# Layer norm statistics in PSUM, joined by one aggregate instruction per block, and the second spectrum product written to PSUM

## The chip, the cores and the metric

The kernel runs on the 8 cores of one Trainium2 chip. Every core computes one of the 8 images on its own, and nothing is exchanged between them. The metric is the device time in microseconds of the slowest core. The engines are TensorE (PE in the profile; PEld is its weight load), VectorE (DVE), ScalarE (ACT), GpSimd (POOL) and the DMA queues, of which SyncE (SP) issues most. All data is float32 in SBUF; what TensorE writes lands in PSUM, which has 8 banks of 512 float32 per partition.

## The reference

The input is x of 8 x 48 x 64 x 64. Four residual stages follow one another, each on a group norm of x: an attention over channels (L0), two convolution blocks (L1, L2) of the same form with different weights, and a recurrence that sweeps over rows and columns (L3). The change touches L1 and L2 only. What one of them computes:

```python
hidden = conv2d(_gn(x), w_hidden, b_hidden)               # 1x1, 48 -> 288 channels
qkv = conv2d(hidden, w_dw, b_dw, groups=288, padding='SAME')   # 3x3
q, k, v = split(qkv, 3, axis=1)                           # 96 channels each
out = irfft2(rfft2(q_patch) * rfft2(k_patch), s=(8, 8))   # 8x8 patches
out = out.reshape(B, 96, 64, 64)
mu, var = mean(out, axis=1), var(out, axis=1)             # over the 96 channels
normed = (out - mu) / sqrt(var + 1e-5) * gamma + beta
x = x + conv2d(v * normed, w_out, b_out)                  # 1x1, 96 -> 48
```

## The kernel before

The image is kept in SBUF as two halves of rows. A convolution block works through it in 8 slabs of 8 rows, 512 pixels; a slab has 4 blocks of 128 pixels, and pixels lie on the partitions from the convolution on, so the 96 channels of q, k and v lie along the free dimension. The last slab is cut in two: pieces 0 to 6 are whole slabs, pieces 7 and 8 (FIRST_HALF, SECOND_HALF) are blocks 0, 1 and blocks 2, 3 of slab 7.

One piece goes through these steps:

- SP and VectorE stage the shifted copies of the slab, and TensorE does the convolution (`conv`, L678 and L685). ScalarE empties each block with three copies (`save_qkv`, L937 to L939), and GpSimd forms the low part of q and k (`low`, L476; for the last two blocks VectorE, L1247).
- TensorE takes the spectrum (`spectrum`, L700): four products of q and k with DFT matrices, one PSUM bank each for a whole slab (`ps_f`), half banks for pieces 7 and 8.
- ScalarE copies two of the four to the SBUF tile `xs` (`save_xs`, L945). VectorE multiplies them with the two others, which it reads from PSUM (`multiply`, L1254, in place in `xs`), and adds the two products into `zsum` (`add_products`, L1260).
- TensorE transforms back (`inverse`, L709) into the bank `ps_o`, or for pieces 7 and 8 into one of the two convolution banks.
- VectorE takes the statistics of the 96 channels of every block (`stats`, L1265). This instruction gives six numbers, for even and odd elements each the count, the mean and count times variance. Five short instructions join them (`moments`, L1272 to L1278) to twice the mean and 96 times the variance. ScalarE takes the root (L949), VectorE the reciprocal and the shift (`scale_shift`, L1283, L1285), and ScalarE normalises (L955).
- GpSimd applies gamma, beta and v (L486 to L490; L492 and L494 in pieces 6 and 7). TensorE turns the result (`turn`, L719), ScalarE and VectorE split it in a high and a low part (L963, L1316), TensorE projects (`project`, L726), and VectorE adds it to the image (L1322).
- Piece 8 is normalised by VectorE alone: `centre_last` (L1292 the mean, L1295) and `gain_last` (L1303 to L1311).

Each engine has its instructions in an order written out by hand, and semaphores tie the engines. In turn `o` of the main loop VectorE does residual of slab o - 3, multiply and add of slab o - 1, staging, stats and moments of slab o - 1, split of slab o - 2, and scale_shift of slab o - 1. TensorE does project (o - 3), spectrum (o - 1), convolution of slab o with the inverse product (o - 1) before its last block, and turn (o - 2). For turn 1 ScalarE's order is the root of slab 0 ahead of the normalising of slab 0 and of the copies of slab 2. Behind the loop both have a written-out tail for the last pieces; VectorE's is

```python
low_last(l); residual(l, SLABS - 3)
stats(l, FIRST_HALF); moments(l, FIRST_HALF)
multiply(l, SECOND_HALF, 0); scale_shift(l, FIRST_HALF); multiply(l, SECOND_HALF, 1)
add_products(l, SECOND_HALF); new_stats(l, SLABS - 3)
stats(l, SECOND_HALF); moments(l, SECOND_HALF); split_yt(l, SLABS - 2)
centre_last(l); gain_last(l); split_yt(l, FIRST_HALF)
```

and TensorE's is project (slab 5), inverse (7), spectrum (8), turn (6), inverse (8), turn (7), project (6), turn (8), project (7), project (8). In the tail ScalarE does the last `save_qkv`, normalise (6), the first copy of `xs` (8), root (7), the second copy, normalise (7), and then the high parts. Behind it stands the group norm of the whole image, which the next stage waits for.

Of the kernel before, what the change touches and what calls it, by code (L numbers as in the profile page):

```python
# [15 lines left out]
ALU = mybir.AluOpType  # L16
# [42 lines left out]
def build(nc, d):  # L59
    ctx = ExitStack()  # L60
    with ctx:
# [48 lines left out]
        ln_stats = put("ln_stats", BLOCKS, 6)  # L110
        ln_gap, ln_square, ln_twice, ln_sum = put("ln_gap", BLOCKS), put("ln_square", BLOCKS), put("ln_twice", BLOCKS), put("ln_sum", BLOCKS)
# [122 lines left out]
        def inverse_out(i):  # L234
            return ps_o if i < FIRST_HALF else ps_qkv[i - FIRST_HALF]

# [329 lines left out]
        def _(pe):  # L566
# [121 lines left out]
            def spectrum(l, i):  # L688
# [5 lines left out]
                wait(pe, prod_done, 2 * (earlier(i) + l * PIECES + 1))  # L694
                if l == 0 and i == 0:
                    pe.wait_ge(dft_rounded, 1)
# [144 lines left out]
        def _(act):  # L841
# [105 lines left out]
            def root(l, i):  # L947
                act.wait_ge(ln_var, i + l * PIECES + 1)
                act.activation(ln_std[:, blocks_of(i)], ln_sum[:, blocks_of(i)], ACT.Sqrt, bias=eps[:, :], scale=1.0 / CQ).then_inc(ln_root, 1)  # L949
# [93 lines left out]
        def _(dve):  # L1043
# [205 lines left out]
            def multiply(l, i, j):  # L1249
# [4 lines left out]
                dve.tensor_tensor(at, at, spectrum_out(i, 2 + j), ALU.mult).then_inc(prod_done, 1)  # L1254

            def add_products(l, i):
# [3 lines left out]
                dve.scalar_tensor_tensor(out=flat(zsum[:, :, :])[:, span(i, CQ)], in0=xs[:, 0, span(i, CQ)], scalar=1.0, in1=xs[:, 1, span(i, CQ)], op0=ALU.mult, op1=ALU.add).then_inc(sum_ready, 1)  # L1260

            def stats(l, i):
                dve.wait_ge(inv_done, i + l * PIECES + 1)
                for k in range(BLOCKS)[blocks_of(i)]:
                    ins = dve.bn_stats(ln_stats[:, k, :], inverse_out(i)[:, k * CQ:(k + 1) * CQ])  # L1265
                ins.then_inc(ln_stat, 1)

            def moments(l, i):
                m = i + l * PIECES
                gap, square, twice, total_, st = [v[:, blocks_of(i)] for v in (ln_gap, ln_square, ln_twice, ln_sum, ln_stats)]  # L1270
                dve.wait_ge(ln_stat, m + 1)
                dve.scalar_tensor_tensor(out=gap, in0=st[:, :, 1], scalar=1.0, in1=st[:, :, 4], op0=ALU.mult, op1=ALU.subtract).then_inc(ln_part, 1)  # L1272
                dve.scalar_tensor_tensor(out=square, in0=st[:, :, 2], scalar=1.0, in1=st[:, :, 5], op0=ALU.mult, op1=ALU.add)
                dve.wait_ge(ln_part, 2 * m + 1)
                dve.scalar_tensor_tensor(out=gap, in0=gap, scalar=1.0, in1=gap, op0=ALU.mult, op1=ALU.mult).then_inc(ln_part, 1)
# [301 lines left out]
```

## Time and profile before

| | us |
|---|---|
| median of 3 runs | 463.9 (461.95 to 464.18) |
| the profiled execution | 465.38 |
| its span, slowest core (core 4) | 463.5 |
| spans of the 8 cores | 458.2 to 463.5 |
| busy in the span: TensorE, weight loads | 377.9, 335.1 |
| busy: VectorE, ScalarE, GpSimd | 296.8, 194.0, 186.8 |

The stages of the span on core 4: up to about 102 us the load and the attention, from there to 206 us the first convolution block (its tail from 186 us), to 309.6 us the second (its tail from 292 us), then the recurrence. A duration is that of one instruction as recorded, and two neighbours on VectorE can overlap by some 0.1 us. In a timeline the bracket tells how long the engine stood idle before the instruction and which instruction released it. The ends of matmuls are modelled.

### The profile page before, as it was taken

The page shows a single profiled execution, that of the slowest core. Times are in us where ns is not written, and L with a number is a line of the kernel's source. Part 1 is how long each engine was busy: PE and PEld are TensorE (multiplying, and loading weights), DVE is VectorE, ACT ScalarE, POOL GpSimd, SP SyncE. Part 2 cuts the span into 40 slices and gives each one's busy share as a digit, 9 for nine tenths or more (in the row PEclk, how much of TensorE's full clock was granted, in tenths as well). Part 3 has the DMA queues.
Part 4 walks back from the last instruction along what each step waited for, and adds up shares of the span by engine and source line. Part 5 has one row for each costly group of instructions (what it writes and reads, how often), then busy time and mean ns, then how long its engine had stood idle before and what let it go on. Part 6 is the DMA issues. An engine that isn't in the chain of part 4 may idle for free. (4 is left out here: it accounts for less than half of the span.)

```text
span 463.5 us, 13999 instructions; the slowest of 8 cores (458.2 to 463.5 us)
## 1 busy us (share of the span) xinstructions
PE 377.9 (82%) x5074; PEld 335.1 (72%) x5074; DVE 296.8 (64%) x1317; ACT 194.0 (42%) x606; POOL 186.8 (40%) x392
## 2 busy tenths in 40 slices
PE   0359695668599999649879999759999996999996
PEld 0349595267488999339769999438889885889885
DVE  4737787543367766961456766966777764677774
ACT  1524346127265555435267555446315773111110
POOL 4122000004367757201145556515555543555773
PEclk9997888669979999759989999758999995999998
DMA  6497920032322200003323200000000000000011
GB/s 163 137 210 126 250 44 0 0 73 58 82 64 50 49 16 0 2 10 67 79 61 78 55 15 1 1 0 6 4 4 6 3 4 4 4 3 5 21 30 29
DMA packets 16469, 21.01 MB, mean 45 GB/s; under 512 B 9584, under 2 KB 10624, under 8 KB 16368
## 3 DMA queue, kind: packets, MB, share of 16 engines
q1 hardware_dynamic: 14560, 13.50, 13.0%
q0 software_dynamic: 1408, 5.83, 5.2%
q8 instruction: 40, 0.66, 0.6%
q10 hardware_dynamic: 432, 0.78, 0.6%
q14 instruction: 29, 0.24, 0.2%
HBM read 7.72 MB, written 0.79 MB: 18 GB/s over the span
## 5 line engine op out<-in xcount | busy, mean ns | idle before, releaser
L764 PE MATMUL bank<-fronts,w_part 112*128 112x32 bf16 x2298 | 112.1, 182 | 8.7 <-DVE fronts L1428 4.6
L544 POOL TENSOR_TENSOR below<-fronts 112x64 f32<-112x64 f32 x260 | 75.6, 291 | 77.2 <-DVE fronts L1409 56.7
L764 PEld LDWEIGHTS bank<-fronts,w_part 112*128 112x128 bf16 x2298 | 88.6, 98 | 24.3 <-issue 3.2
L678 PE MATMUL bank<-w_conv,taps 128*128 128x288 f32 x504 | 79.4, 304 | 8.6 <-ACT v_ring L939 8.4
L787 PE MATMUL bank<-fronts,w_part 112*128 112x64 bf16 (+1 forms) x1155 | 81.6, 199 | 0.0
L678 PEld LDWEIGHTS bank<-w_conv,taps 128*128 128x128 f32 x504 | 72.3, 193 | 10.2 <-ACT v_ring L939 9.0
L1409 DVE TENSOR_TENSOR fronts<-bank,below 112x32 f32<-112x32 f32 x514 | 73.4, 183 | 7.2 <-PE bank L764 3.3
L476 POOL TENSOR_TENSOR qk_lo<-qk_now,qk_hi 128x384 fp32r<-128x384 f32 x30 | 32.7, 1090 | 81.2 <-ACT v_ring L939 75.2
L787 PEld LDWEIGHTS bank<-fronts,w_part 112*128 112x128 bf16 x1155 | 53.8, 99 | 0.0
L804 PE MATMUL bank<-fronts,one_part 112*128 112x128 bf16 (+3 forms) x195 | 44.0, 233 | 0.8 <-ACTq L1029 0.5
L937 ACT CAST qk_hi<-bank 128x192 fp32r<-128x192 f32 x64 | 21.2, 331 | 47.8 <-PE bank L685 33.1
L700 PE MATMUL bank<-qk_hi,dft 128*128 128x384 f32 (+1 forms) x144 | 37.9, 330 | 0.8 <-POOL qk_lo L476 0.4
L618 PE MATMUL bank<-w_att,taps 128*128 128x288 f32 x196 | 35.9, 329 | 0.8 <-DMA taps<-xm 0.8
L618 PEld LDWEIGHTS bank<-w_att,taps 128*128 128x128 f32 x196 | 30.3, 210 | 1.1 <-DMA taps<-xm 1.1
L1026 ACT COPY cols_in<-bank 48x32 f32<-48x32 f32 x128 | 26.9, 210 | 8.3 <-PE bank L804 5.3
L700 PEld LDWEIGHTS bank<-qk_hi,dft 128*128 128x128 f32 x144 | 25.7, 188 | 4.0 <-POOL qk_lo L476 3.1
L1254 DVE TENSOR_TENSOR xs<-xs,bank 128x384 f32<-128x384 f32 (+1 forms) x36 | 17.6, 507 | 16.3 <-PE bank L700 10.3
L1121 DVE CAST taps<-taps 128x630 fp32r<-128x630 f32 x16 | 10.3, 645 | 25.4 <-DMA taps<-xh 24.0
L685 PE MATMUL bank<-w_conv,taps_c 128*128 128x288 f32 x112 | 24.1, 303 | 1.7 <-DMA taps_c<-taps 1.7
L700 PE MATMUL bank<-qk_lo,dft 128*128 128x384 f32 (+1 forms) x72 | 23.4, 325 | 0.0
L955 ACT ACTIVATE z<-bank,ln_shift,ln_rstd 128x96 f32<-128x96 f32 x60 | 21.2, 436 | 2.3 <-DVE ln_shift L1285 2.3
L1322 DVE SCALAR_TENSOR_TENSOR x_rows<-bank,b_out,x_rows 64x512 f32<-64x512 f32 (+1 forms) x18 | 12.3, 684 | 15.4 <-PE bank L726 15.2
(184 smaller groups left out, 670.1 us busy)
## 6 DMA issues: line engine op xcount, KB each, us to landing
taps<-xm SPq DMA_DIRECT2D x21, 160.0 KB, 2.4
taps<-xh SPq DMA_DIRECT2D x35, 80.0 KB, 2.2
raw<-in_taps POOLq DMA_DIRECT2D x2, 720.0 KB, 8.4
raw<-in_raw_small POOLq DMA_DIRECT2D x2, 720.0 KB, 8.9
taps_c<-taps SPq DMA_DIRECT2D x34, 40.0 KB, 2.0
taps<-xm SPq DMA_DIRECT2D x21, 63.0 KB, 6.7
taps_c<-taps SPq DMA_DIRECT2D x34, 36.0 KB, 2.0
raw<-in_taps POOLq DMA_DIRECT2D x2, 576.0 KB, 8.2
```

The lines of the kernel that those rows point to most:

```text
L476: pool.tensor_tensor(qk_lo[:, at, :], qk_now[:, at, :], qk_hi[:, o % 2, at, :].bitcast(F32), ALU.subtract).then_inc(lo_ready, 1)
L544: pool.tensor_tensor(below[0:SPAN, s % BELOWS, at:, :], fronts[0:SPAN, s, at:2, 1:1 + U], upper(s, at, 2 - at)[:, :, 1:1 + U], ALU.subtrac ...
L618: mm = pe.matmul(ps_att[b % QKV_BANKS][:, 0:6 * C], att_pixels(p, o % SLOTS, k), flat(w_att[:, p]), start=(p == 0), stop=(p == ATT_PASSES ...
L678: pe.matmul(ps_qkv[b % 2][:, 0:3 * CQ], pass_pixels(p, o % SLOTS, b), w_conv[l][:, p, :], start=(p == 0), stop=False)
L685: mm = pe.matmul(ps_qkv[b % 2][:, 0:3 * CQ], pass_pixels(p, o % SLOTS, b), w_conv[l][:, p, :], start=False, stop=(p == PASSES - 1))
L700: mm = pe.matmul(spectrum_out(i, n), dft[:, part, f, :], v[:, :, c0:c0 + CQ], start=(t == 0), stop=(t == 2))
L764: mm = pe.matmul(out, w_part[part][0:SPAN, 3 * way + du, :], front[:, :, du:du + U], start=first and du == 0, stop=last and du == 2, skip_ ...
L787: pe.matmul(rest_out(m, part, len(piece)), w_part[order][0:SPAN, 3 * rest_way(run_, m, part) + du, :], front[:, :, du:du + U], start=order ...
L804: mm = pe.matmul(ps_sum[i % 2][:, 0:k * U].rearrange("p (n u) -> p n u", u=U), one_part[0:SPAN, :], upper(first + LAG * part, part, k, ste ...
L937: act.copy(qk_hi[:, o % 2, k, :], ps[:, 0:2 * CQ])
L1026: act.copy(cols_in[HALF * (r % 2):HALF * (r % 2) + C, pw:W:2, r // 2], src[HALF * pw:HALF * pw + C, n - first, :]).then_inc(turned, 1)
L1409: dve.tensor_tensor(fronts[0:SPAN, m, part, 1:1 + U], ps_lower[part][(m // GROUP_SLOTS) % 2][0:SPAN, U * (m % GROUP_SLOTS):U * (m % GROUP_ ...
```

## The change

The statistics are written to PSUM, in columns 384 to 407 of the bank that holds the inverse product. One aggregate instruction per block of 128 pixels reads its six numbers there and writes mean and variance to the small SBUF tile `ln_mv`; root, shift and centring take their operands from that, and L1292 is gone. The product of the second `xs` copy is written back to the PSUM bank of its second factor, and `add_products` reads it there. TensorE gets one more wait ahead of each spectrum, since that bank is now read until the sum is made.

```diff
-        ln_stats = put("ln_stats", BLOCKS, 6)
-        ln_gap, ln_square, ln_twice, ln_sum = put("ln_gap", BLOCKS), put("ln_square", BLOCKS), put("ln_twice", BLOCKS), put("ln_sum", BLOCKS)
+        ln_mv = put("ln_mv", BLOCKS, 2)
...
+        def ln_stats(i):
+            return inverse_out(i)[:, BLOCKS * CQ:BLOCKS * (CQ + 6)].rearrange("p (k n) -> p k n", n=6)
...
                 wait(pe, prod_done, 2 * (earlier(i) + l * PIECES + 1))
+                wait(pe, sum_ready, earlier(i) + l * PIECES + 1)
...
-                act.activation(ln_std[:, blocks_of(i)], ln_sum[:, blocks_of(i)], ACT.Sqrt, bias=eps[:, :], scale=1.0 / CQ).then_inc(ln_root, 1)
+                act.activation(ln_std[:, blocks_of(i)], ln_mv[:, blocks_of(i), 1], ACT.Sqrt, bias=eps[:, :], scale=1.0).then_inc(ln_root, 1)
...
-                dve.tensor_tensor(at, at, spectrum_out(i, 2 + j), ALU.mult).then_inc(prod_done, 1)
+                dve.tensor_tensor(spectrum_out(i, 3) if j else at, at, spectrum_out(i, 2 + j), ALU.mult).then_inc(prod_done, 1)
...
-                dve.scalar_tensor_tensor(out=flat(zsum[:, :, :])[:, span(i, CQ)], in0=xs[:, 0, span(i, CQ)], scalar=1.0, in1=xs[:, 1, span(i, CQ)], op0=ALU.mult, op1=ALU.add).then_inc(sum_ready, 1)
+                dve.scalar_tensor_tensor(out=flat(zsum[:, :, :])[:, span(i, CQ)], in0=xs[:, 0, span(i, CQ)], scalar=1.0, in1=spectrum_out(i, 3), op0=ALU.mult, op1=ALU.add).then_inc(sum_ready, 1)
...
-                    ins = dve.bn_stats(ln_stats[:, k, :], inverse_out(i)[:, k * CQ:(k + 1) * CQ])
+                    ins = dve.bn_stats(ln_stats(i)[:, k, :], inverse_out(i)[:, k * CQ:(k + 1) * CQ])
...
             def moments(l, i):
-                m = i + l * PIECES
-                gap, square, twice, total_, st = [v[:, blocks_of(i)] for v in (ln_gap, ln_square, ln_twice, ln_sum, ln_stats)]
-                dve.wait_ge(ln_stat, m + 1)
-                dve.scalar_tensor_tensor(out=gap, in0=st[:, :, 1], scalar=1.0, in1=st[:, :, 4], op0=ALU.mult, op1=ALU.subtract).then_inc(ln_part, 1)
-                dve.scalar_tensor_tensor(out=square, in0=st[:, :, 2], scalar=1.0, in1=st[:, :, 5], op0=ALU.mult, op1=ALU.add)
-                dve.wait_ge(ln_part, 2 * m + 1)
-                dve.scalar_tensor_tensor(out=gap, in0=gap, scalar=1.0, in1=gap, op0=ALU.mult, op1=ALU.mult).then_inc(ln_part, 1)
-                dve.scalar_tensor_tensor(out=twice, in0=st[:, :, 1], scalar=1.0, in1=st[:, :, 4], op0=ALU.mult, op1=ALU.add)
-                dve.wait_ge(ln_part, 2 * m + 2)
-                dve.scalar_tensor_tensor(out=total_, in0=gap, scalar=CQ / 4.0, in1=square, op0=ALU.mult, op1=ALU.add).then_inc(ln_var, 1)
+                dve.wait_ge(ln_stat, i + l * PIECES + 1)
+                for k in range(BLOCKS)[blocks_of(i)]:
+                    ins = dve.bn_aggr(ln_mv[:, k, :], ln_stats(i)[:, k, :])
+                ins.then_inc(ln_var, 1)
...
-                dve.scalar_tensor_tensor(out=ln_shift[:, blk], in0=ln_twice[:, blk], scalar=-0.5, in1=ln_rstd[:, blk],
+                dve.scalar_tensor_tensor(out=ln_shift[:, blk], in0=ln_mv[:, blk, 0], scalar=-1.0, in1=ln_rstd[:, blk],
                                          op0=ALU.mult, op1=ALU.mult).then_inc(ln_ready, 1)
...
-                then_wait(dve.scalar_tensor_tensor(out=ln_shift[:, blk], in0=ln_twice[:, blk], scalar=-0.5, in1=ln_twice[:, blk], op0=ALU.mult, op1=ALU.add))
                 dve.wait_ge(y_turned, SLABS - 2 + l * PIECES)
                 for k in range(BLOCKS)[blk]:
-                    dve.scalar_tensor_tensor(out=z[:, o % 2, k, :], in0=inverse_out(SECOND_HALF)[:, k * CQ:(k + 1) * CQ], scalar=ln_shift[:, k:k + 1],
+                    dve.scalar_tensor_tensor(out=z[:, o % 2, k, :], in0=inverse_out(SECOND_HALF)[:, k * CQ:(k + 1) * CQ], scalar=ln_mv[:, k, 0:1],
                                              in1=gamma[l], op0=ALU.subtract, op1=ALU.mult).then_inc(z_last, 1)
```

## Rows read from the trace of the kernel before

**Rows 1.** Window view, second block's steady part: PE, PEld, DVE, ACT, POOL; clock, DMA.

```profile
239.00:288.00 49.00, 49.00 (x328) 45.81 (x326) 32.89 (x95) 30.55 (x103) 26.00 (x26) 1.00 0.18 39
```

**Rows 2.** The same view, the two block ends.

```profile
186.00:206.00 20.00, 9.73 (x38) 5.75 (x37) 15.16 (x49) 8.06 (x20) 3.16 (x4) 0.61 0.01 1
...
292.00:309.60 17.60, 9.86 (x38) 5.90 (x37) 14.37 (x48) 5.75 (x18) 4.66 (x6) 0.62 0.00 0
```

**Rows 3.** Timeline, start of the second block: start us, us, instruction [idle before].

```profile
231.60 0.17 DVE L1272 SCALAR_TENSOR_TENSOR ln_gap<-ln_stats 128x4 f32<-128x4 f32 x1
...
232.19 0.30 ACT L949 ACTIVATE ln_std<-ln_sum,eps 128x4 f32<-128x4 f32 x1 [7.96 <-DVE ln_sum L1278]
...
234.95 2.53 PE L678 MATMUL bank<-w_conv,taps 128*128 128x288 f32 x9 [3.21 <-ACT v_ring L939]
```

**Rows 4.** Timeline, end of the first block, slab 6's gain to slab 8.

```profile
187.97 1.00 POOL L492 TENSOR_TENSOR z<-z,v_ring 128x384 f32<-128x384 f32 x1 [2.86 <-ACT z L955]
...
188.14 0.84 DVE L1272 SCALAR_TENSOR_TENSOR ln_gap<-ln_stats 128x2 f32<-128x2 f32 x1
...
189.04 0.99 POOL L494 TENSOR_TENSOR z<-z,v_ring 128x384 f32<-128x384 f32 x1
189.09 0.96 DVE L1276 SCALAR_TENSOR_TENSOR ln_twice<-ln_stats 128x2 f32<-128x2 f32 x1
...
190.18 0.89 PE L719 MATMUL bank<-eye_and_inverse,z 128*96 128x128 f32 x4 [1.68 <-POOL z L494]
...
191.16 0.36 DVE L1260 SCALAR_TENSOR_TENSOR zsum<-xs 128x192 f32<-128x192 f32 x1
...
191.57 1.01 PE L709 MATMUL bank<-zsum,eye_and_inverse 128*128 128x192 f32 x2 [0.50 <-DVE zsum L1260]
...
192.61 0.43 DVE L1265 BATCH_NORM_STATS2 ln_stats<-bank 128x6 f32<-128x96 f32 x2 [0.38 <-PE bank L709]
...
193.54 0.68 DVE L1316 TENSOR_TENSOR yt_lo<-bank,yt_hi 96x512 fp32r<-96x512 f32 x1
...
194.14 0.15 DVE L1292 SCALAR_TENSOR_TENSOR ln_shift<-ln_twice 128x2 f32<-128x2 f32 x1
```

**Rows 5.** VectorE's groups by line and shape: busy us, mean ns of one, idle before.

```profile
L1254 DVE TENSOR_TENSOR xs<-xs,bank 128x384 f32<-128x384 f32 x28 | 15.0, 553 | 16.3 <-PE bank L700 10.3 <-ACT xs L945 6.0
...
L1260 DVE SCALAR_TENSOR_TENSOR zsum<-xs 128x384 f32<-128x384 f32 x14 | 11.7, 839 | 0.5
...
L1247 DVE TENSOR_TENSOR qk_lo<-qk_now,qk_hi 128x384 fp32r<-128x384 f32 x2 | 1.1, 558 | 0.0
...
L1058 DVE BATCH_NORM_AGGREGATE chan_mv<-x_stats 128x2 f32<-128x24 f32 x4 | 1.1, 263 | 0.2
```

**Rows 6.** Timeline, start of the second block, slab 1's sum and inverse product.

```profile
236.95 1.04 DVE L1260 SCALAR_TENSOR_TENSOR zsum<-xs 128x384 f32<-128x384 f32 x1
...
237.28 0.68 PE L685 MATMUL bank<-w_conv,taps_c 128*128 128x288 f32 x2
...
238.05 0.95 PE L709 MATMUL bank<-zsum,eye_and_inverse 128*128 128x384 f32 x2
```

**Rows 7.** Timeline of TensorE and its weight loads in the first block.

```profile
146.38 0.45 PE L700 MATMUL bank<-qk_hi,dft 128*128 128x384 f32 x1 [0.40 <-POOL qk_lo L476]
...
156.13 0.19 PEld L700 LDWEIGHTS bank<-qk_hi,dft 128*128 128x128 f32 x1 [0.20 <-POOL qk_lo L476]
...
156.26 0.34 PE L700 MATMUL bank<-qk_hi,dft 128*128 128x384 f32 x1
```

**Rows 8.** Timeline, end of the first block, slab 6.

```profile
182.84 0.92 DVE L1272 SCALAR_TENSOR_TENSOR ln_gap<-ln_stats 128x4 f32<-128x4 f32 x1
...
184.37 0.15 DVE L1278 SCALAR_TENSOR_TENSOR ln_sum<-ln_gap,ln_square 128x4 f32<-128x4 f32 x1
...
186.42 1.40 ACT L955 ACTIVATE z<-bank,ln_shift,ln_rstd 128x96 f32<-128x96 f32 x4 [0.45 <-DVE ln_shift L1285]
```

**Rows 9.** Durations in ns (min/median/max) of the statistics instruction.

```profile
L1265 DVE BATCH_NORM_STATS2 ln_stats<-bank x64: 240/248/269, 122.9 to 298.8; 128x6 f32<-128x96 f32 x64
```

## The prediction

> **What bounds the kernel now.** I read the busy time by stage first. Between 239 and 288 us, the steady part of the second conv block, TensorE is busy for all 49.00 us at clock 1.00, VectorE for 32.89 [rows 1]. What VectorE saves there is worth nothing. The scan behind the second block holds nothing that the diff touches. The two block ends (186 to 206, 292 to 309.6) are different: TensorE is busy for 9.73 of 20 us and 9.86 of 17.6 us, VectorE for 15.16 and 14.37 [rows 2]. So next comes the timeline of a block end and of a block start, to see who waits for VectorE there.
>
> In the block start TensorE stands still until 234.95: ScalarE had waited 7.96 us for ln_sum and only then emptied the qkv banks [rows 3]. The statistics of slab 0 are on that path. In the block end the reader is to see two long instructions: L1272 (0.84 us) and L1276 (0.96 us) on operands of 128x2. L1272 starts at 188.14 and ends at 188.98, with GpSimd's L492 (187.97 to 188.97); L1276 starts at 189.09 and ends at 190.05, with L494 (189.04 to 190.03) [rows 4]. L1272 on 128x4 takes 0.17 where GpSimd is idle [rows 3]. So a VectorE instruction with two SBUF tensors waits here for a whole GpSimd instruction. The big sum L1260 shows it too: 839 ns on average, though L1247, as wide and also with two SBUF tensors, took 558; L1254, with one operand in PSUM, has a mean of 553 [rows 5].
>
> **The change, part by part.** The sum is made against the profiled execution: 465.38 us, of which 463.5 are span and 1.9 lie around it. The median shown is 463.9, 1.5 lower; I take the saving off the median.
>
> Price of an aggregate, which the trace has only for 128x24 from SBUF: 263 ns [rows 5]. Lower end: a small instruction starting 0.08 after the last one (five moments instructions fit in 0.56 us). Upper end: 0.263 each without overlap, so four are 0.40 to 1.05 us. A quarter of the elements should stand nearer the low end: I take 0.12 between starts and 0.20 for the last, 0.56 for four and 0.32 for two. Writes to PSUM by VectorE have no row. Lower end: nothing. Upper end: the product at twice its element time, 0.4 us for 384 columns and 0.2 for 192. I take nothing, as reads of PSUM cost nothing beside SBUF (553 against 558).
>
> Block starts. The five instructions of moments run from 231.60 until ScalarE starts at 232.19, less 0.04 for the hand-over [rows 3]; four aggregates take 0.56. No change (between 0.15 less and 0.5 more per block). Then the sum for slab 1, L1260, takes 1.04 from 236.95, and the inverse product starts at 238.05, though the last conv matmuls (two from 237.28, 288 columns each, 0.24 apart at the lower clock level, 1.2 GHz) would let it start at 237.78 [rows 6]. With one operand in PSUM the sum takes 0.55. Saving 0.27, in both blocks: 0.5. In the first block TensorE also waits 0.40 at 146.38 for qk_lo [rows 7]. GpSimd makes it from what ScalarE writes, and in ScalarE's order the root, which waits for moments, stands ahead of that; the shorter L1260 ahead of moments gives back 0.3.
>
> Block end, slab 6. Moments runs from 182.84 to 184.52, L1272 alone 0.92 [rows 8]. Four aggregates, one input each and that in PSUM, wait for no GpSimd instruction (L1265, of that kind, never took over 269 ns [rows 9]): done at 183.4. The root, the two copies of xs, split, two products, sum and shift then end at about 185.5 instead of 186.39. But ScalarE has the last qkv eviction to do before it normalises, until 185.97 (L955 starts at 186.42 behind 0.45 idle [rows 8]). So normalise starts at 186.00: 0.42 saved, the rest of the 1.1 is hidden by that eviction. All of GpSimd's work on slab 6 and the turn on TensorE move by this, from 190.15 to 189.73.
>
> Block end, slab 7. Moments now starts at 188.14 and ends 190.13; two aggregates end at about 188.25 (stats also starts 0.3 earlier). The root ends at 188.6. Late next is ln_shift, L1285, again two SBUF tensors: it meets L494, now 188.62 to 189.61, and ends at 189.65. Then the second product and the sum, 192 columns each, 0.36 apiece as L1260 at 191.16, with hand-overs 0.80: zsum is there at 190.45 and not at 191.52. The turn of slab 6 has left TensorE by then (189.73 and four transposes). The inverse product of slab 8 starts at 190.45, not 191.57 [rows 4]: 1.12 saved.
>
> Block end, slab 8. From there VectorE is busy almost throughout to the group norm. From the end of stats (193.04) to L1316 (193.54) lie 0.50; two aggregates take 0.24 between starts and 0.04 before: 0.22 saved. L1292 (0.15 from 194.14) and the wait on it, some 0.03, go: 0.18 saved. The block end gives 1.12 + 0.22 + 0.18 = 1.5, twice: 3.0.
>
> The new wait on sum_ready. It stands ahead of 17 spectra, and what is queued behind it is all of TensorE's work. The inverse product of the slab before waited for the same value and stands ahead of it in TensorE's order, so it is always met. Its own cost: behind the waits now there the weight load idled 0.20 and started at 156.13, while the matmul starts at 156.26, after the matmuls before it [rows 7]. One more wait, some 0.1, fits in these 0.13. I take nothing; were nothing hidden it is 14 in the bound stretches x 0.1 = 1.4.
>
> Sum: 0.5 + 0.3 + 3.0 = 3.8 less: 461.6 by the profiled execution, **460.1 us** by the median.
>
> A rule of the Trainium skill speaks against this change. The trace: L1247 with both inputs in SBUF 558 ns, L1254 with one in PSUM 553 [rows 5]. The page "VectorE: DVE Perf Modes", section "The TRN2 errata — SBUF-src ops pay a fixed extra latency per instruction", has VectorE pay 58 cycles fixed for an SBUF source and 120 for a PSUM one. By that, an estimate from the page, each aggregate and sum on the path is 62 cycles (65 ns) dearer, eight per block, 1.0 us in all, and the time 461.1; the two rows show no such difference, so I leave it out of the sum.
>
> **The rivals.**
> A: the aggregates do not overlap, 0.263 each. For it: the one aggregate row has that length; against it: that one reads four times as much. Block starts lose 4 x 0.263 - 0.56 = 0.5 each, slab 8 loses 0.29 each, slabs 6 and 7 stay under the eviction and under L494. 3.8 - 1.0 - 0.6 = 2.2 saved; with half of the upper price of the new wait (0.7) 1.5 saved: 462.4.
> B: TensorE keeps its full clock longer. The block end has a mean of 0.61 over 20 us [rows 2]; with levels of 1 and 0.5 that is 4.4 us at full clock, until 190.4, just behind the 1.68 us that TensorE idles before the turn [rows 4]. That idle shrinks a little, and the turn and the inverse product come close together. Were the full clock kept through the inverse product, its 1.01 would halve: 0.5 per block, 1.0 in all: 459.1. Against it: VectorE alone still fills the rest of the block end.
> C, the other side: an aggregate is a slow, multi-pass instruction, at 0.6 us each. Place: block start and block end. Starts lose 4 x 0.5 = 2.0 each to the forecast; slab 6 ends moments at 185.24, 0.72 later than now, so 1.14 on the forecast; slab 8 loses 0.96. In all 8.2 - 3.8 = 4.4 slower: 468.3. It decides from about 0.5 us per aggregate (466.3). Against it: 24 elements took 0.263 in all.
> D: PSUM writes at the upper price: 0.4 in each block start, 0.2 in each end, 1.2: 461.3, on the edge of A's side.
>
> **How the numbers follow.** Forecast 0.60 (its own range, with D, 459.4 to 461.5), A 0.22, B 0.12, C 0.06. About 0.5% (2.3 us) is what a measurement of this kernel tells from no change. Forecast and B are faster by more: 0.72; A is within it: 0.22; C slower: 0.06. The range takes in B, A and a us for which core is slowest: 458.0 to 463.3.
>
> **What would show it.** L1272 and L1276 are gone; in their place some 64 aggregates of 0.15 to 0.25 us at equal length whether GpSimd is busy or not. The sum drops from 839 to about 555 ns. The inverse product of slab 8 starts 1.1 us sooner after the last conv than now, and L1285 of slab 7 is the long one, near 0.9 us. The second block's steady part stays fully busy and as long as it was. The prediction is wrong if aggregates stand over 0.3 us, if GpSimd still holds VectorE up at the aggregates, or if the matmuls in the steady part draw apart at each spectrum.

## The result, and the profile after

Over 20 runs each, the kernel before took 465.31 us (median; 461.95 to 471.31) and the changed kernel 460.02 us (456.82 to 466.30). The ratio is 0.9893, with a 95% interval of 0.9869 to 0.9917: 5.0 us saved, between 3.9 and 6.1 (the two medians alone differ by 5.3). The forecast was 3.8 us less, 460.1 us. It was set against a median of 463.9 us from three runs; against the median of 20 the same 3.8 would have given 461.5. That 460.1 was forecast and 460.02 measured is therefore luck: the starting point was 1.4 us too low, and the saving was put 1.2 to 1.5 us too small.

The profiled execution of the changed kernel took 463.48 us with a span of 461.7, and that is longer than most of its runs. In it cores 2 and 3 had a granted clock of 0.81 through the steady part of the first block; the spans of the other six lie between 453.0 and 458.1 us. So the rows below are read on core 4 (span 458.1), which is also the core whose rows stand for the kernel before.

VectorE's groups by line and shape, after, columns as in [rows 5]:

```profile
L1257 DVE TENSOR_TENSOR bank<-xs,bank 128x384 f32<-128x384 f32 x14 | 7.8, 561 | 0.0
L1263 DVE SCALAR_TENSOR_TENSOR zsum<-xs,bank 128x384 f32<-128x384 f32 x14 | 7.7, 554 | 0.5
L1257 DVE TENSOR_TENSOR xs<-xs,bank 128x384 f32<-128x384 f32 x14 | 7.7, 553 | 15.7 <-PE bank L703 9.7 <-ACT xs L948 6.0
...
L1274 DVE BATCH_NORM_AGGREGATE ln_mv<-bank 128x2 f32<-128x6 f32 x64 | 6.6, 163 | 0.6
...
L1282 DVE SCALAR_TENSOR_TENSOR ln_shift<-ln_mv,ln_rstd 128x4 f32<-128x4 f32 x14 | 2.3, 163 | 0.5
...
L1282 DVE SCALAR_TENSOR_TENSOR ln_shift<-ln_mv,ln_rstd 128x2 f32<-128x2 f32 x2 | 1.4, 722 | 0.1
```

The sum is down from 839 to 554 ns [rows 5]. The product written to PSUM takes 561 ns where the one written to SBUF takes 553. The 64 aggregates take 163 ns each on average. The last two rows are one line of code: 163 ns for 14 instructions and 722 ns for the two of slab 7. That line reads two SBUF tensors, and there it meets GpSimd.

The windows that answer to [rows 1] and [rows 2], with their columns. The two of the block ends are cut at the same instructions as before: from the inverse product of slab 7, and to 6.0 and 3.6 us behind the first instruction of the group norm:

```profile
183.90:202.10 18.20, 8.94 (x39) 5.46 (x37) 13.24 (x39) 8.47 (x22) 3.17 (x4) 0.64 0.01 1
239.00:288.00 49.00, 49.00 (x330) 45.87 (x329) 31.63 (x91) 30.02 (x102) 28.74 (x29) 1.00 0.16 36
288.60:304.40 15.80, 8.68 (x39) 5.38 (x37) 12.46 (x38) 6.13 (x20) 4.66 (x6) 0.70 0.00 1
```

The steady part is as full as it was: TensorE is busy for all 49.00 us, VectorE for 1.3 us less, and that is worth nothing. Both block ends are 1.8 us shorter from there on and hold less of VectorE by 1.9 and 1.9 us.

The timeline of the first block's end, which answers to [rows 4] and [rows 8] (L1274 is the aggregate, L1282 the shift, L1263 the sum, PE L722 the turn of slab 6, PE L712 the inverse product of slab 8):

```profile
185.68 1.00 POOL L494 TENSOR_TENSOR z<-z,v_ring 128x384 f32<-128x384 f32 x1 [2.29 <-ACT z L958]
...
185.99 0.26 DVE L1274 BATCH_NORM_AGGREGATE ln_mv<-bank 128x2 f32<-128x6 f32 x2
...
186.76 0.99 POOL L496 TENSOR_TENSOR z<-z,v_ring 128x384 f32<-128x384 f32 x1
...
187.04 0.73 DVE L1282 SCALAR_TENSOR_TENSOR ln_shift<-ln_mv,ln_rstd 128x2 f32<-128x2 f32 x1
...
187.90 0.61 PE L722 MATMUL bank<-eye_and_inverse,z 128*96 128x128 f32 x4 [1.43 <-POOL z L496]
188.08 0.35 DVE L1263 SCALAR_TENSOR_TENSOR zsum<-xs,bank 128x192 f32<-128x192 f32 x1
...
188.49 0.59 PE L712 MATMUL bank<-zsum,eye_and_inverse 128*128 128x192 f32 x2
...
189.11 0.44 DVE L1268 BATCH_NORM_STATS2 bank<-bank 128x6 f32<-128x96 f32 x2
```

What the reader is to see: the aggregates of slab 7 run from 185.99 to 186.25 in the middle of GpSimd's L494 (185.68 to 186.68) and take 0.26 for two. The shift does not get away: it starts at 187.04, inside L496 (186.76 to 187.75), and ends at 187.77 with it. The turn waits 1.43 us for GpSimd, where before it waited 1.68 [rows 4]. And the inverse product of slab 8 takes 0.59, where before it took 1.01 [rows 4]; no edit touches it.

The start of the second block, which answers to [rows 3] and [rows 6]:

```profile
227.82 0.40 DVE L1274 BATCH_NORM_AGGREGATE ln_mv<-bank 128x2 f32<-128x6 f32 x4
228.25 0.30 ACT L952 ACTIVATE ln_std<-ln_mv,eps 128x4 f32<-128x4 f32 x1 [7.86 <-DVE ln_mv L1274]
...
231.01 2.53 PE L680 MATMUL bank<-w_conv,taps 128*128 128x288 f32 x9 [3.39 <-ACT v_ring L942]
...
233.01 0.56 DVE L1263 SCALAR_TENSOR_TENSOR zsum<-xs,bank 128x384 f32<-128x384 f32 x1
233.34 0.68 PE L687 MATMUL bank<-w_conv,taps_c 128*128 128x288 f32 x2
233.82 1.48 PE L712 MATMUL bank<-zsum,eye_and_inverse 128*128 128x384 f32 x2
```

Four aggregates take 0.40; the root starts 0.43 after the first of them, where it was 0.59 for the five instructions (231.60 to 232.19 [rows 3]). The sum now ends before the last conv matmuls do, and the inverse product follows those matmuls directly, 2.81 after TensorE's restart instead of 3.10 (234.95 to 238.05). It takes 1.48 us, where it took 0.95 [rows 6]: on this core TensorE came back to its full clock sooner before than after. The windows around it, in the columns of [rows 1], before and then after:

```profile
238.00:239.00 1.00, 0.95 (x4) 0.63 (x5) 1.00 (x1) 0.68 (x3) 0.85 (x1) 0.92 0.00 0
```

```profile
236.00:237.00 1.00, 1.00 (x6) 1.00 (x6) 0.70 (x6) 0.78 (x2) 0.00 (x0) 0.55 0.20 41
```

In both TensorE had been busy almost without a break from its restart on. What this is worth stands behind the table below.

Where the 5 us came from is best read from the distances between the starts of the nine inverse products of a block. These are subtractions of the starts in the timelines, each the median of the 8 cores, in us:

```
distance                        before, block 1 / 2   after, block 1 / 2
inverse 0 to 1                  14.32 / 12.50         14.00 / 12.11
inverse 2 to 3                  10.43 /  9.93         10.09 /  9.80
inverse 3 to 4                   9.77 /  9.78          9.76 /  9.77
inverse 4 to 5                  10.11 /  9.80          9.93 /  9.77
inverse 6 to 7                   4.95 /  4.98          4.59 /  4.58
inverse 7 to 8                   5.41 /  5.41          4.43 /  4.44
inverse 8 to the group norm      8.42 /  8.43          7.65 /  7.65
```

The three last lines are the block end: 0.37 + 0.98 + 0.77 = 2.1 us per block, 4.2 in all. The block starts give 0.32 and 0.39, and two places in the first block 0.34 and 0.18. That makes 5.4, and the same two places in the second block (0.13 and 0.03) make it 5.6, against 5.0 (3.9 to 6.1) measured. The block ends are firm: before, the first two of their three distances lie within 0.01 us of each other on all cores, and so does the third on most. The first line is not: from core to core it lies between 13.96 and 14.70 before in the first block and between 12.27 and 12.68 in the second, and what varies is how late VectorE gets to the statistics of slab 0. Only its last part is firm, from TensorE's restart to inverse product 1: 3.09 or 3.10 on every core before, 2.81 at most after.

The distance from inverse product 1 to 2, left out of the table, is either about 10.0 or, mostly, 10.5 to 11.4 us, on some cores the one and on others the other, in both kernels and both blocks. It goes with TensorE's clock. Before, inverse product 1 takes 0.91 to 0.95 us in four of the 16 block starts, where the clock is back by then, and the distance is 10.01 or 10.02; in the other twelve it takes 1.55 to 1.65, and the distance is 10.5 to 11.4. After, with cores 2 and 3 left aside, 0.91 to 1.08 us go with 9.9 to 10.0, 1.48 with 10.6 to 11.3, and two in between (1.19 and 1.44) with 10.1 and 10.4. Why the clock comes back sooner on one core than on another stays open. Both kinds stand in both kernels; 4 of 16 block starts before and 4 of 12 after are too few to say whether the change makes the short one more frequent. It makes single executions differ by some 1 us per block. More still comes from ahead of the change: before, inverse product 0 of the first block starts between 110.5 and 116.0 us, latest on core 4, and this is why core 4 is the slowest.

### The profile page after: what moved, and what is told of

It is laid out like the page before. It is cut to its first block and busy times, and to the rows that moved or that the text cites. A ratio compares the mean times of both kernels' runs of the same rounds, so it can differ in the third digit from the quotient of the medians.

```text
span 461.7 us, 13971 instructions; the slowest of 8 cores (453.0 to 461.7 us)
## 1 busy us (share of the span) xinstructions
PE 386.2 (84%) x5074; PEld 345.6 (75%) x5074; DVE 284.4 (62%) x1289; ACT 194.0 (42%) x606; POOL 185.9 (40%) x392
## 5 line engine op out<-in xcount | busy, mean ns | idle before, releaser
L680 PE MATMUL bank<-w_conv,taps 128*128 128x288 f32 x504 | 85.9, 323 | 6.2 <-ACT v_ring L942 5.5
L680 PEld LDWEIGHTS bank<-w_conv,taps 128*128 128x128 f32 x504 | 78.7, 216 | 8.0 <-ACT v_ring L942 6.2
L703 PE MATMUL bank<-qk_hi,dft 128*128 128x384 f32 (+1 forms) x144 | 40.3, 348 | 0.5 <-DVE qk_lo L1250 0.5
L620 PE MATMUL bank<-w_att,taps 128*128 128x288 f32 x196 | 33.7, 313 | 0.3 <-DMA taps<-xm 0.2
L703 PEld LDWEIGHTS bank<-qk_hi,dft 128*128 128x128 f32 x144 | 28.5, 211 | 2.5 <-DVE qk_lo L1250 1.2
L620 PEld LDWEIGHTS bank<-w_att,taps 128*128 128x128 f32 x196 | 28.0, 194 | 0.8 <-DMA taps<-xm 0.8
L687 PE MATMUL bank<-w_conv,taps_c 128*128 128x288 f32 x112 | 25.5, 319 | 0.8 <-DMA taps_c<-taps 0.8
L703 PE MATMUL bank<-qk_lo,dft 128*128 128x384 f32 (+1 forms) x72 | 24.9, 345 | 0.0
L1124 DVE CAST taps<-taps 128x630 fp32r<-128x630 f32 x16 | 8.4, 522 | 25.0 <-DMA taps<-xh 23.5
L958 ACT ACTIVATE z<-bank,ln_shift,ln_rstd 128x96 f32<-128x96 f32 x60 | 21.4, 453 | 2.9 <-DVE ln_shift L1282 2.9
L941 ACT COPY qk_now<-bank 128x192 f32<-128x192 f32 x64 | 22.0, 344 | 0.0
```

The lines of the kernel that those rows point to most:

```text
L620: mm = pe.matmul(ps_att[b % QKV_BANKS][:, 0:6 * C], att_pixels(p, o % SLOTS, k), flat(w_att[:, p]), start=(p == 0), stop=(p == ATT_PASSES ...
L680: pe.matmul(ps_qkv[b % 2][:, 0:3 * CQ], pass_pixels(p, o % SLOTS, b), w_conv[l][:, p, :], start=(p == 0), stop=False)
L687: mm = pe.matmul(ps_qkv[b % 2][:, 0:3 * CQ], pass_pixels(p, o % SLOTS, b), w_conv[l][:, p, :], start=False, stop=(p == PASSES - 1))
L703: mm = pe.matmul(spectrum_out(i, n), dft[:, part, f, :], v[:, :, c0:c0 + CQ], start=(t == 0), stop=(t == 2))
L941: act.copy(qk_now[:, k, :], ps[:, 0:2 * CQ])
```

## The experiments

Ratios are to the kernel before, with 95% intervals. "Distance" always means the table above.

**1. Only the layer norm part.** The products, the sum and TensorE's wait stay as before.

```
-    dve.tensor_tensor(spectrum_out(i, 3) if j else at, at, ...)
+    dve.tensor_tensor(at, at, ...)
-    in1=spectrum_out(i, 3)          (sum)
+    in1=xs[:, 1, span(i, CQ)]
-    wait(pe, sum_ready, ...)
```

> Only the layer norm part of the change: statistics in PSUM and one aggregate per block; both products stay in SBUF and the extra wait of TensorE is absent. Theory L (the gain is the wait of two-SBUF-input instructions for GpSimd at the block end): nearly the whole block-end gain is here, from the 6th to the 8th inverse product 1.3 us shorter per block, and 0.8 behind it; 4.3 of the some 5 us are saved, ratio to the kernel before 0.990 to 0.992. Theory B (the gain goes with VectorE's busy time, of which the layer norm part holds two thirds): 3.4 us, ratio 0.9925 to 0.994.

Measured: 459.71 us, ratio 0.9883 (0.9851 to 0.9915). The block-end distances of the first block are 4.59, 4.43 and 7.65, those of the whole change; in the second they are 4.58, 4.58 and 7.91. The sum of 384 columns is back to a mean of 822 ns, while that of slab 8 (192 columns) takes 0.36, as GpSimd is idle beside it. So the layer norm part alone gives the block end's 2.1 us in the first block and 1.8 in the second, where the inverse product of slab 8 ran at less than full clock on five of eight cores (0.84 to 0.96 us). The ratio lies just below the 0.990 to 0.992 that were expected, and theory B's 0.9925 to 0.994 is outside its interval.

**2. Only the product part**, on the kernel before: the second product in PSUM, the sum reading it there, and the new wait.

```
-    dve.tensor_tensor(at, at, ...)
+    dve.tensor_tensor(spectrum_out(i, 3) if j else at, at, ...)
-    in1=xs[:, 1, span(i, CQ)]
+    in1=spectrum_out(i, 3)          (sum)
+    wait(pe, sum_ready, earlier(i) + l * PIECES + 1)
```

> Only the products: the second one goes to PSUM, the sum reads it there, with the extra wait of TensorE; the five moments instructions stay. Theory L: block ends unchanged within 0.1 us, since the half-width sums there met no GpSimd instruction; the block starts are 0.3 us shorter each, ratio 0.998 to 0.999. Theory B: a third of the gain, 1.6 us, ratio 0.9965. If the extra wait costs TensorE anything, the steady interval between inverse products, 9.77 us, grows.

Measured: 463.99 us, ratio 0.9978 (0.9956 to 1.0000), some 1.0 us. VectorE's row of the sum and, below it, the timeline of its first block end:

```profile
L1261 DVE SCALAR_TENSOR_TENSOR zsum<-xs,bank 128x384 f32<-128x384 f32 x14 | 7.8, 554 | 0.5
```

```profile
185.24 1.00 POOL L492 TENSOR_TENSOR z<-z,v_ring 128x384 f32<-128x384 f32 x1 [2.87 <-ACT z L956]
...
185.41 0.84 DVE L1273 SCALAR_TENSOR_TENSOR ln_gap<-ln_stats 128x2 f32<-128x2 f32 x1
...
186.32 0.99 POOL L494 TENSOR_TENSOR z<-z,v_ring 128x384 f32<-128x384 f32 x1
186.37 0.96 DVE L1277 SCALAR_TENSOR_TENSOR ln_twice<-ln_stats 128x2 f32<-128x2 f32 x1
...
188.84 1.01 PE L710 MATMUL bank<-zsum,eye_and_inverse 128*128 128x192 f32 x2 [0.33 <-DVE zsum L1261]
```

The sum is at 554 ns, and the block end is the old one, with the old durations of 0.84 and 0.96 and the old distances (4.98, 5.42, 8.43). The inverse product of slab 8 is at 1.01 again. The inverse product 1 comes 2.81 us after TensorE's restart on nearly every core, as in the whole change. But the distance from 0 to 1 fell by 0.09 and 0.10 only (14.23 and 12.41), not by the 0.3 expected, since the restart itself came 0.2 later. In the first block that is within what it varies by from core to core; in the second it lies at the upper end of it (9.56 to 9.65 after inverse product 0, before 9.18 to 9.58), and why is open. The rest of what this part gives lies at the places of the first block where the sum is in the way. The time alone does not decide between the two theories, as 0.9965 lies in the interval too; the unchanged block ends do. The steady distance is 9.78 against 9.77 and 9.78 before: the new wait costs nothing.

**3. Statistics in SBUF.** The whole change, but the aggregates read their statistics from an SBUF tile. It asks whether an aggregate escapes because its input is in PSUM, or because it has one input.

```
+    ln_stats_sb = put("ln_stats", BLOCKS, 6)
     def ln_stats(i):
-        return inverse_out(i)[:, BLOCKS * CQ:BLOCKS * (CQ + 6)].rearrange(...)
+        return ln_stats_sb
```

> The whole change, but the six statistics numbers lie in an SBUF tile again, so the aggregates read SBUF with one input. If only the second SBUF input makes an instruction wait for GpSimd, the aggregates stay at 0.16 us each, with GpSimd busy too, and the time is that of the whole change within 0.3 us. If the statistics' place in PSUM is what takes the wait away, those of slabs 6 and 7 become 0.5 to 0.9 us long and the kernel is 1 to 2 us slower than the whole change.

Measured: 460.30 us, ratio 0.9901 (0.9873 to 0.9928), in which the whole change's 0.9893 lies. The aggregates' row (count, then minimum, median and maximum in ns, and first and last start):

```profile
L1275 DVE BATCH_NORM_AGGREGATE ln_mv<-ln_stats x64: 148/150/185, 118.2 to 288.2; 128x2 f32<-128x6 f32 x64
```

The longest of 64 is 185 ns, though GpSimd is busy at the same places: the two of slab 7 start at 181.51, inside GpSimd's L495 (181.09 to 182.09), and take 0.25. The block-end distances are 4.59, 4.44 and 7.55. So one SBUF input is enough to escape, wherever it lies. Keeping the statistics in PSUM, half of the change's title, brings nothing here. In detail it even costs a little behind slab 8: the instruction behind its two aggregates starts 0.16 us after the first of them with the statistics in SBUF (185.05 to 185.21) and 0.28 with them in PSUM (189.59 to 189.87), and the last distance is 7.55 against 7.65. From 4 to 5 in the first block it is the other way, 10.01 against 9.93.

**4. The whole change once more**, beside the three above.

> The changed kernel itself, beside the others on the same chip: ratio to the kernel before 0.987 to 0.992, and block ends 2.1 us shorter each (1.35 from the 6th to the 8th inverse product, 0.8 behind it).

Measured: 458.99 us, ratio 0.9867 (0.9835 to 0.9899).

**5 and 6. Two probes of the wait itself.** Each puts two small VectorE instructions behind the aggregates and ahead of the root. The first reads two SBUF tensors, the second one from SBUF and one from PSUM; everything else is equal, and their output isn't used. The semaphore that makes both wait for the aggregates is left out of the lines.

```
     (behind the aggregates, probe 5)
+    for n in range(2):
+        dve.scalar_tensor_tensor(out=probe_out[:, blk, n],
+            in0=ln_mv[:, blk, 0], scalar=1.0, in1=ln_mv[:, blk, 1],
+            op0=ALU.mult, op1=ALU.add)
     (probe 6)
-            in1=ln_mv[:, blk, 1]
+            in1=ln_stats(i)[:, blk, 1]
```

> The changed kernel with two more VectorE instructions behind each group of aggregates, each on two SBUF tensors of 128x4 or 128x2, into a scratch tile that nothing reads. Theory L: 0.15 to 0.17 us each where GpSimd is idle, but in slabs 6 and 7 of both blocks the first one lasts until GpSimd's running instruction ends, 0.3 to 0.9 us. Rival (the long moments instructions of before came from their place behind the statistics or from reading them strided): all stay at 0.16.

> As e8, but the second tensor of the two additional instructions is read from PSUM (a column of the statistics). Theory L: all 36 stay at 0.15 to 0.17 us, also in slabs 6 and 7 where those of e8 took up to 0.49. Rival (any instruction put there waits): the first one of slabs 6 and 7 lasts 0.4 us again.

Measured: 458.77 and 459.00 us, one run each, so these times say nothing; the durations do. The probes' rows, two inputs in SBUF first, then one:

```profile
L1280 DVE SCALAR_TENSOR_TENSOR probe_out<-ln_mv x36: 147/158/483, 119.0 to 290.3; 128x4 f32<-128x4 f32 x28, 128x2 f32<-128x2 f32 x8
```

```profile
L1280 DVE SCALAR_TENSOR_TENSOR probe_out<-ln_mv,bank x36: 149/154/164, 120.8 to 293.6; 128x4 f32<-128x4 f32 x28, 128x2 f32<-128x2 f32 x8
```

And slab 7 in the first block's end, the timeline of the probe with two inputs in SBUF, then of the one with one:

```profile
181.84 1.00 POOL L495 TENSOR_TENSOR z<-z,v_ring 128x384 f32<-128x384 f32 x1 [2.31 <-ACT z L959]
...
182.44 0.49 DVE L1280 SCALAR_TENSOR_TENSOR probe_out<-ln_mv 128x2 f32<-128x2 f32 x2
...
182.92 0.99 POOL L497 TENSOR_TENSOR z<-z,v_ring 128x384 f32<-128x384 f32 x1
...
183.49 0.44 DVE L1288 SCALAR_TENSOR_TENSOR ln_shift<-ln_mv,ln_rstd 128x2 f32<-128x2 f32 x1
```

```profile
184.11 1.00 POOL L495 TENSOR_TENSOR z<-z,v_ring 128x384 f32<-128x384 f32 x1 [2.31 <-ACT z L959]
...
184.71 0.22 DVE L1280 SCALAR_TENSOR_TENSOR probe_out<-ln_mv,bank 128x2 f32<-128x2 f32 x2
...
185.19 0.99 POOL L497 TENSOR_TENSOR z<-z,v_ring 128x384 f32<-128x384 f32 x1
...
185.50 0.70 DVE L1288 SCALAR_TENSOR_TENSOR ln_shift<-ln_mv,ln_rstd 128x2 f32<-128x2 f32 x1
```

Both probes are issued 0.60 us after the start of the same GpSimd instruction. With two SBUF tensors the pair takes 0.49 and ends at 182.93, just behind L495 (182.84); with one of them in PSUM it takes 0.22 and ends at 184.93, 0.18 before L495 does (185.11). The longest single probe is 483 ns against 164. Size, operation and place are equal; only where the second input lies differs. The shift shows the same: in both it ends within 0.02 us of L497 (183.93 against 183.91, and 186.20 against 186.18). The Trainium skill, page "SBUF — State Buffer", section "SBUF: two separate sides", states it as an exclusive lock on a port pair that VectorE and GpSimd share: a VectorE instruction with two SBUF inputs needs it against a GpSimd instruction that reads SBUF, and whichever of the two starts first holds it for its whole instruction. The two probes agree, 0.49 against 0.22.

**7. The mean in PSUM too.** What is late next, after the change, is the shift of slab 7 (0.73). Here the aggregates write mean and variance into columns of the inverse product's bank, for every slab but the last, so that the shift has one SBUF input.

```
+    def ln_mv(i):
+        if i == SECOND_HALF:
+            return ln_mv_last
+        return inverse_out(i)[:, BLOCKS * (CQ + 6):BLOCKS * (CQ + 8)].rearrange(...)
-    dve.bn_aggr(ln_mv[:, k, :], ...)
+    dve.bn_aggr(ln_mv(i)[:, k, :], ...)
-    in0=ln_mv[:, blk, 0]            (shift; the root likewise)
+    in0=ln_mv(i)[:, blk, 0]
```

> The changed kernel, with mean and variance of all pieces but the last in PSUM beside the statistics, so that ln_shift has one SBUF tensor only. Theory L: the one long ln_shift of each block end (0.72 us) drops to 0.16 and the sum of slab 8 is there 0.5 us sooner; but TensorE then still has the turn of slab 6 ahead of the inverse product, so the intervals stay 4.43 and 7.65 and the kernel is within 0.3 us of the changed one. Rival: VectorE's chain still sets the inverse product of slab 8; then the kernel is 1 us faster (0.5 per block end).

Measured: 457.53 us, ratio 0.9850 (0.9815 to 0.9885). Its first block end, in the timeline:

```profile
183.84 0.99 POOL L501 TENSOR_TENSOR z<-z,v_ring 128x384 f32<-128x384 f32 x1
...
184.12 0.16 DVE L1287 SCALAR_TENSOR_TENSOR ln_shift<-bank,ln_rstd 128x2 f32<-128x2 f32 x1
...
184.60 0.35 DVE L1268 SCALAR_TENSOR_TENSOR zsum<-xs,bank 128x192 f32<-128x192 f32 x1
...
184.98 0.61 PE L727 MATMUL bank<-eye_and_inverse,z 128*96 128x128 f32 x4 [1.43 <-POOL z L501]
...
185.43 0.49 PE L717 MATMUL bank<-zsum,eye_and_inverse 128*128 128x192 f32 x2
```

The shift is at 0.16, inside GpSimd's instruction. But zsum is there at 184.95, and TensorE comes to it at 185.43 only, since the turn of slab 6, ahead of it in TensorE's order, waits for GpSimd until 184.98. The distance from 7 to 8 falls by 0.14 only, from 4.43 to 4.29. The ratio is lower than that of the change (0.9867 to 0.9893) by more than the 0.3 us expected, but the intervals overlap; experiments 10 and 11 come back to that.

**8 and 9. TensorE's order.** The inverse product of slab 8 ahead of the turn of slab 6, once on top of experiment 7 and once on the change alone.

```
-    turn(l, SLABS - 2)
     inverse(l, SECOND_HALF)
+    turn(l, SLABS - 2)
     turn(l, FIRST_HALF)
```

> e5 and TensorE's order at the block end changed: inverse product of slab 8 ahead of the turn of slab 6. Theory L: with both obstacles gone the interval from the 7th to the 8th inverse product falls from 4.43 to about 3.9 us, the split of slab 6 is still in time, and the kernel is 0.9 to 1.0 us faster than the changed one (ratio to the kernel before about 0.986). Rival: the turn of slab 6, now behind, makes GpSimd's result wait and the tail behind the inverse product grows by what was won; no difference.

> The changed kernel with TensorE's order changed alone. Theory L: the inverse product still starts when the sum is made, behind the long ln_shift, so the interval stays 4.43 us; the turn of slab 6 comes 0.7 us later, and the split of slab 6 with it by 0.1 to 0.3: the same or up to 0.6 us slower in all. Rival: TensorE's order alone held the inverse product back; then 0.5 us faster per block end.

Measured: 458.73 us, ratio 0.9870 (0.9835 to 0.9906), with the mean in PSUM; 459.06, ratio 0.9876 (0.9845 to 0.9906), without. In the first of them the distance from 7 to 8 falls further, to 3.87, but the last one rises from 7.55 to 7.94. In the second it stays 4.43 and the last one rises from 7.65 to 8.04. The 0.9 to 1.0 us that theory L expected of experiment 8 did not come; its rival did. The ratios themselves lie among those of the change (0.9867 to 0.9893) and resolve nothing of this size. The timeline of the second shows why, on core 5, where inverse product and turn both run at full clock (0.59 and 0.60 us; PE L712 the inverse product of slab 8, ACT L966 the copy of slab 6's turn, L1312 the split that needs it):

```profile
185.05 0.59 PE L712 MATMUL bank<-zsum,eye_and_inverse 128*128 128x192 f32 x2 [2.01 <-DVE zsum L1263]
...
186.11 0.58 ACT L966 CAST yt_hi<-bank 96x512 fp32r<-96x512 f32 x1 [0.99 <-PE bank L722]
...
186.73 0.69 DVE L1312 TENSOR_TENSOR yt_lo<-bank,yt_hi 96x512 fp32r<-96x512 f32 x1 [0.32 <-ACT yt_hi L966]
```

VectorE, which sets the rest of the block end, now waits 0.32 us for the turn that was put back, and 0.46 on core 1, where the turn took 0.73. What the inverse product gains by going first, the turn gives back.

**10 and 11. The change and the mean in PSUM, side by side.** The first has no edit, the second that of experiment 7.

> The changed kernel again, beside the next one, in more rounds: ratio to the kernel before 0.985 to 0.990.

> Mean and variance in PSUM again, in more rounds. By the intervals of the first run (7th to 8th inverse product 4.29 against 4.43, and 0.1 to 0.2 behind it) it is 0.2 to 0.3 us per block faster than the changed kernel, 0.5 in all: a ratio to the kernel before lower by 0.001. If the 1.2 us between the two medians of different jobs was real, lower by 0.002 to 0.003.

Measured: 459.66 us, ratio 0.9886 (0.9865 to 0.9908), and 458.53 us, ratio 0.9845 (0.9818 to 0.9872). The mean in PSUM is 1.1 us faster by the medians and 0.4% by the ratios, and their intervals just overlap; experiment 7 pointed the same way. Of it, the distances show 0.13 per block from 7 to 8, and behind 8 another 0.10 in the first block and 0.34 in the second, 0.7 us in all; the rest is open. By the medians it is the fastest kernel of the study; that it is faster than the change is likely, but the times alone do not show it.

## Why the prediction came out as it did, step by step

**The mechanism.** The prediction had small VectorE instructions with two SBUF tensors wait out a GpSimd instruction, and one-input aggregates escape it. Experiments 3, 5 and 6 show it: 185 ns at most for one input from SBUF, 164 for one SBUF and one PSUM input, 483 for two SBUF inputs. The prediction gave two reasons for the aggregates' escape together, one input and that in PSUM. One input suffices.

**The price of an aggregate: mis-sized.** It was bounded between 0.08 apart and 0.263 each, and the value taken was 0.12 apart and 0.20 for the last, 0.56 for four. Measured: 0.163 for one, about 0.08 apart, 0.40 for four and 0.26 for two, the lower end. So "block starts: no change" for moments was wrong: on core 4 the root of slab 0 starts 0.16 sooner after the first of them. The row of 263 ns is four times as wide an aggregate; it is still 264 ns after the change, and the nearest row in length was the small VectorE instruction. Rival A (0.263 each) falls with it, and C (0.6 each) far more.

**The sum L1260.** Foretold 0.55 and 0.27 sooner for the inverse product in each block start. Measured 554 ns and 0.28 to 0.29, from TensorE's restart on. At 146.38 the prediction gave back 0.3 in the first block; the distance from 2 to 3 gave 0.34, and another place, from 4 to 5, gave 0.18 that the prediction did not have. Experiments 1 and 2 take them apart. From 2 to 3 the layer norm part alone saves 0.16 (10.27) and the product part 0.21 (10.22). From 4 to 5 the layer norm part saves 0.30 (9.81) and the product part costs 0.08 (10.19). So the prediction put on the sum what the aggregates share; through which of the waits they act from 4 to 5 was not tried.

**Slab 6 and slab 7 in the block end: 1.12 foretold, 1.35 measured.** Two steps ran as written: the turn of slab 6 is limited by the last eviction, and slab 7's late link is the shift. The third is a near tie: the prediction had TensorE free before the sum was made, and in the trace the sum ends at 188.43 and TensorE comes to it at 188.49. Experiment 9 takes the turn out of the way and leaves the distance at 4.43, so the sum counts as much as the turn. The sizes were off. Normalise starts 0.58 sooner after the inverse product of slab 6 than before, not 0.42: ScalarE's instructions overlap where they stand back to back (L942 at 183.98 takes 0.26, and L958 starts at 184.11), and the prediction added them end to end. The shift takes 0.73, not "near 0.9", for the same reason one step on: all is earlier against GpSimd. And TensorE comes to the inverse product 0.59 after the turn starts, not 0.72 (189.73 to 190.45) as foretold.

**Slab 8 and behind it: 0.40 foretold, 0.77 measured. This is the term that was most mis-sized.** Moments and L1292 gave 0.18 and 0.17, against 0.22 and 0.18. The other 0.42 is the inverse product of slab 8, 0.59 instead of 1.01. TensorE's clock in narrow windows around it, after (187.90 to 190.10: the turn, the inverse product, what follows), and before, in the same columns as [rows 1]:

```profile
187.90:188.50 0.60, 0.60 (x5) 0.38 (x5) 0.53 (x3) 0.60 (x2) 0.00 (x0) 1.00 0.00 0
188.50:189.10 0.60, 0.58 (x3) 0.28 (x2) 0.60 (x1) 0.60 (x2) 0.46 (x1) 1.00 0.00 0
189.10:190.10 1.00, 0.15 (x1) 0.16 (x2) 0.93 (x6) 0.25 (x2) 0.71 (x2) 0.50 0.00 0
```

```profile
190.20:190.80 0.60, 0.60 (x4) 0.43 (x4) 0.47 (x4) 0.46 (x2) 0.00 (x0) 0.65 0.00 0
190.80:191.50 0.70, 0.26 (x2) 0.00 (x0) 0.67 (x3) 0.62 (x2) 0.00 (x0) 0.50 0.00 0
191.50:192.60 1.10, 1.01 (x2) 0.50 (x2) 0.70 (x2) 0.60 (x2) 0.80 (x2) 0.50 0.00 0
```

Before, TensorE idled for 1.68 us ahead of the turn and for 0.50 behind it [rows 4], the granted clock fell from 2.4 to 1.2 GHz during the turn, and the inverse product ran at 1.2 GHz. After, it idled for 1.43 us, turn and inverse product stand together, both ran at 2.4 GHz, and the clock fell behind them. This is rival B, which the prediction kept apart with a chance of 0.12 and "0.5 per block". It did not exclude the forecast: both came true at once, and 0.42 stands against its 0.5.

The durations of this inverse product on all 8 cores in both block ends, counted from the timelines, bear it out:

```
                          0.59 us   0.68 to 0.85   0.96 to 1.01
before                       1           0             15
after                       12           4              0
the whole change again      14           2              0
layer norm part alone        8           5              3
product part alone           0           0             16
```

What it is worth can be read within one kernel. In experiment 1 the inverse product takes 1.00 us on core 0 and the distance behind it is 8.06; on core 1 it takes 0.59, and the distance is 7.65 (first block): 0.41 for the clock alone. It can also hold through the old code, on one core of the kernel before:

```profile
185.97 0.59 PE L709 MATMUL bank<-zsum,eye_and_inverse 128*128 128x192 f32 x2 [0.77 <-DVE zsum L1260]
```

That is core 5 before, with 1.68 us idle ahead of its turn too: 0.59, and the distance behind it is 8.17 there, while it is 8.42 on the median core. There the distance is shorter by 0.25 only. VectorE comes to the statistics of slab 8 0.70 after the inverse product starts, against 1.04 on the other cores, and where the rest is lost was not followed. So the idle time does not settle it by itself: with the work closer together the clock held in most block ends (34 of 48 in the three kernels with the layer norm part in the table), with the old spacing in 1 of 32. Which of the gaps matters was not tried.

**The new wait and the PSUM writes: nothing, as taken.** The steady distance is 9.76 or 9.77 against 9.77 and 9.78; the product into PSUM is 561 against 553 ns. Rival D falls. The rule of the Trainium skill weighed there ("VectorE: DVE Perf Modes", "The TRN2 errata — SBUF-src ops pay a fixed extra latency per instruction": 62 cycles more for a source in PSUM, an estimate of 65 ns) is not borne out in the durations: the same aggregate takes a median of 150 ns from SBUF (experiment 3) and 154 from PSUM. The 0.10 to 0.12 us behind slab 8 in experiment 3 lie between instructions; whether they are this latency is not shown.

**The sum.** By the distances: block ends 4.2 for 3.0 foretold, block starts 0.7 for 0.5, the inner places 0.7 for 0.3; 5.6 for 3.8, and 5.0 by the runs. The direction was that of the prediction, and so were the places, but for the one from 4 to 5 and the inner ones of the second block. Of the 1.8 between the two sums, 0.8 is the clock at slab 8.

## What to carry to other kernels

Where GpSimd works beside VectorE, look for small VectorE instructions that take as long as GpSimd's and end with them: put one input in PSUM, or use an operation with one input, and the wait goes. It went here for operands from 128x2 to 128x384. When a link on the path gets shorter, price also what the engine behind it does with its clock: with less idle time ahead of it, a short matmul may run at the full clock, here in 0.59 us and not 1.01. Write down rivals that don't exclude the forecast as additions to it, and give the time of both together.

## What the runs showed of the hardware that was not expected

An aggregate of 6 elements takes 0.15 to 0.16 us and starts 0.08 us after the one ahead, whether it reads SBUF or PSUM, and one with a single SBUF input waits for no GpSimd instruction (185 ns at most in 64). With a few tenths of a microsecond less of idle time ahead of and between six short matmuls, the last two ran at 2.4 GHz on most cores: 0.59 us in 12 of 16 block ends, where it had been 0.96 to 1.01 in 15 of 16. At a block start the clock is back by inverse product 1 on some cores and not on others, in both kernels, and that is worth up to 1.4 us from there to inverse product 2. Moving a matmul that was ready ahead of one that was late (experiments 8 and 9) brought it forward by 0.42 us with the mean in PSUM and gave back 0.4 behind it, since the late one feeds the engine that sets the end.
